# Splitting the second attention of a software-pipelined block into two stages, one period apart

### What is the reference?

```python
x = x + layernorm(attn(layernorm(x)))   # "A": 16 heads of 64; k and v pass a causal convolution of 4 taps and silu,
                                        # q and k an rms norm; scores get a decay; the output is gated by silu(x Wg)
x = x + layernorm(ffn(layernorm(x)))

def ffn(x):
    h = rms(x) * n1_w
    q, k, v = heads(h @ wq.T), heads(h @ wk.T), heads(h @ wv.T)      # 16 heads of 8
    q, k = rms(q) * qn_w, rms(k) * kn_w
    attn = softmax(causal(q @ k.T * 8 ** -0.5))
    ao = (attn @ v) @ wo.T;  ao[..., :32] = 0
    x = x + ao                                                        # "the second attention" ends here
    xf = rms(x) * n2_w
    wts = top2(softmax(xf @ gate_w.T))                                # 4 experts, 2 are kept
    moe = sum(wts[:, e] * expert_e(xf) for e in range(4));  moe[..., :32] = 0
    return x + moe
```

### What does the change do?

Stage B is split. The new stage "C" keeps its old period and holds the output projection of the first attention, the norm, the projections to queries, keys and values, and the pads, which are now turned and copied late in the period, behind the gate logits of the next block. The rest of B (scores, values, output, routing, first expert) moves one period later and E one more, so that there are 36 segments. The scores and values of the second attention no longer follow the pads: they stand in twos between the key and query projections of the first attention. The expert layers move from between the projections to between the turns of keys and queries. The query projections use work banks, the outputs of the second attention spare banks, and the last quarter of the value projection (v11) moves to the start of the next period. The two residuals x1 of successive blocks get a buffer each. The core of the diff (run lists of the engines: only the new ones):

```diff
+WORK = ([("A", "q00"), ("A", "k00"), ("A", "cum"), ("A", "k01"), ("A", "q01"), ("A", "k10"), ("C", "qk"), ("A", "q10"),
+         ("A", "k11"), ("A", "q11")]
+        + [("A", n) for n in ("kT0", "qT0", "kT1", "qT1", "kT2", "qT2")]
+        + [("B", "oB0"), ("B", "oB1"), ("A", "kT3"), ("A", "qT3"), ("B", "aT"), ("E", "down0"), ("E", "down1"),
+           ("B", "wo0"), ("B", "wo1"),
+           ("A", "g00"), ("A", "g01"), ("A", "g10"), ("A", "g11"), ("X", "xT"), ("X", "gate_logits"), ("C", "kpT"), ("C", "qpT"),
+           ("B", "xfT"),
            ("B", "route"), ("B", "e1a"), ("B", "e1b"), ("X", "v00"), ("X", "v01")])
-SPARE = [("A", "q00"), ("E", "e2a"), ("B", "attn_out"), ("E", "e3a"), ("E", "e2b"), ("B", "hT"), ("B", "qkv0"), ("B", "qkv1"),
-         ("A", "q01"), ("A", "q10"), ("A", "q11"), ("E", "e0"), ("X", "v10"), ("X", "v11")]
+SPARE = [("C", "attn_out"), ("B", "outB0"), ("C", "hT"), ("A", "v11"), ("B", "outB1"), ("C", "vv"), ("X", "v10")]
 ATTENTION = [("B", f"B{p}") for p in range(PAIRS)] + [("A", f"A{p}") for p in range(PAIRS)]
-SCORES = [("E", "e3b"), ("E", "e2c")] + ATTENTION + [("A", "yTa"), ("A", "yTb")]
+SCORES = (ATTENTION[:PAIRS] + [("E", n) for n in ("e2a", "e3a", "e0", "e2b", "e3b", "e2c")] + ATTENTION[PAIRS:]
+          + [("A", "yTa"), ("A", "yTb")])
 TURNED = ["kT0", "qT0", "kT1", "qT1", "kT2", "qT2", "kT3", "qT3", "yTa", "yTb"]
-BLOCKS_AHEAD = {"X": 2, "A": 1, "B": 0, "E": -1}
+BLOCKS_AHEAD = {"X": 2, "A": 1, "C": 0, "B": -1, "E": -2}
...
+            run(act, project_q("q00"), tanh_kg_of("k00"), attend_b(0, 1), tanh_kg_of("k01"), project_q("q01"), attend_b(2, 3),
+                ("C", copy_hT), tanh_kg_of("k10"), ("C", copy_qk), attend_b(4, 5), project_q("q10"),
+                ("B", lambda s: copy_outT_b(s, 0)), tanh_kg_of("k11"), project_q("q11"), attend_b(6, 7),
+                ("A", lambda s: tanh_of_v(s, 3)), ("E", fetch_gelu), gelu_of("e2a", h2a), gelu_of("e3a", h3a),
+                ("B", lambda s: copy_outT_b(s, 1)), turn("kT", k_turned, 0), gelu_of("e0", h0), turn("qT", q_turned, 0),
+                gelu_of("e2b", h2b), ("C", copy_v), turn("kT", k_turned, 1), gelu_of("e3b", h3b), turn("qT", q_turned, 1),
+                gelu_of("e2c", h2c), ("E", fetch_exp), turn("kT", k_turned, 2), turn("qT", q_turned, 2), attend_a(0),
+                turn("kT", k_turned, 3), attend_a(1), turn("qT", q_turned, 3), ("B", copy_aT), attend_a(2, 3),
+                ("B", keep_head), attend_a(4), tanh_kg_of("g00"), tanh_kg_of("g01"),
+                attend_a(5), tanh_kg_of("g10"), tanh_kg_of("g11"), ("X", copy_xT), attend_a(6),
+                ("X", gate), ("C", copy_k_pads), ("C", copy_q_pads), ("B", copy_xfT), attend_a(7), ("B", tanh_e1), ("B", route), ("B", hi_e1), ("B", keep),
+                v_unit(0), v_unit(1), v_unit(2), ("A", turned_y))
...
-                        dve.wait_ge(*multiplied(seg, f"A{PAIRS - 1}"))
-                    silu(seg, V_UNITS[n], tanh_a[:, n % 2, :], (tanh_v.sem, seg.of(tanh_v, n + 1)),
+                    block = "A" if n == 3 else "X"
+                    reader = segments[seg.n - 1] if n == 3 else seg
+                    if "A" in reader.offset:
+
+                        dve.wait_ge(*multiplied(reader, f"A{PAIRS - 1}"))
+                    silu(seg, V_UNITS[n], tanh_a[:, n % 2, :], (tanh_v.sem, seg.at(block, tanh_v, n + 1)),
                          vs[:, t, half * 8:half * 8 + 8, 0:DH])
-                return "X", stage
+                return "A" if n == 3 else "X", stage
...
+            run(dve, silu_kg("k00"), ("A", take_cum), sum_qk("q", 0, 0), ("E", route_weights), ("C", stats_of_o),
+                sum_qk("k", 0, 0), ("C", layernorm_o), ("C", stats_of_b), silu_kg("k01"), sum_qk("q", 0, 1),
+                ("C", layernorm_b), sum_qk("k", 0, 1), ("C", split_hT), silu_kg("k10"), ("C", root_b),
+                sum_qk("q", 1, 0), sum_qk("k", 1, 0), silu_kg("k11"), sum_qk("q", 1, 1), sum_qk("k", 1, 1), ("A", root_qk),
+                ("A", lambda s: scale_qk(s, 0)), silu_v(3), gelu_lo("e2a", h2a), turn("kT", k_turned, 0),
+                turn("qT", q_turned, 0), ("A", lambda s: scale_qk(s, 1)), gelu_lo("e3a", h3a), turn("kT", k_turned, 1),
+                turn("qT", q_turned, 1), gelu_lo("e2b", h2b), turn("kT", k_turned, 2), turn("qT", q_turned, 2),
+                ("B", outputs_b), turn("kT", k_turned, 3), turn("qT", q_turned, 3), gelu_lo("e0", h0), gelu_lo("e3b", h3b),
+                gelu_lo("e2c", h2c), copy(0), copy(1), ("E", lambda s: mix(s, (0, 1, 2, 3))), ("E", stats_of_out),
+                copy(2), ("X", stats_x), ("E", finish), ("B", residual_b), ("X", layernorm_x), ("C", pads), copy(3), ("C", first_norm),
+                silu_kg("g00"), silu_kg("g01"), ("B", normalize_b), copy(4), silu_kg("g10"), silu_kg("g11"),
+                ("X", split_xT), copy(5), ("X", gates), ("B", split_xfT), ("A", lambda s: sum_o(s, 0)), copy(6), ("B", route),
+                ("B", swiglu), ("A", lambda s: sum_o(s, 1)), copy(7), ("X", gates_log_first), ("A", lambda s: sum_o(s, 2)),
+                ("A", root_o), ("A", scale_o), silu_v(0), silu_v(1), silu_v(2), ("X", gates_log_rest), ("A", split_y))
...
-            def qkv_b(t):
+            def project_b(name, first, end):
                 def stage(seg):
-                    bank, full = take(seg, f"qkv{t}")
+                    bank, full = take(seg, name)
                     pe.wait_ge(*used(seg, "hT"))
-                    for a, b in PARTS:
-                        last = pe.matmul(bank[:, 0:3 * D], hT[:, a, t * P:(t + 1) * P], wqkv[:, b],
-                                         start=(a, b) == PARTS[0], stop=(a, b) == PARTS[-1])
+                    width = end - first
+                    for t in range(TT):
+                        for a, b in PARTS:
+                            last = pe.matmul(bank[:, t * width:(t + 1) * width], hT[:, a, t * P:(t + 1) * P],
+                                             wqkv[:, b, first:end], start=(a, b) == PARTS[0], stop=(a, b) == PARTS[-1])
                     last.then_inc(full, 1)
-                return "B", stage
+                return "C", stage
...
             def scores_b(seg, p):
                 slot, n = score_ring.place(seg, f"B{p}")
                 if p == 0:
-                    pe.wait_ge(*used(seg, "kpT"))
-                    pe.wait_ge(q_spread.sem, seg.of(q_spread, 1))
-                if p == 2:
-                    pe.wait_ge(*used(seg, "qpT"))
+                    pe.wait_ge(*used(segments[seg.n - 1], "kpT"))
...
             def values_b(seg, g):
                 if g == 0:
-                    wait_used(pe, seg, [name for block, name in SPARE if block in seg.offset and block != "X"])
-                    pe.wait_ge(o_copied.sem, seg.at("B", o_copied, PAIRS))
+                    pe.wait_ge(*used(segments[seg.n - 1], "vv"))
+                name = f"outB{g // 2}"
+                bank, full = take(seg, name) if g % 2 == 0 else (work_of(seg, name)[0], work_filled[place(seg, name)[0]])
                 kept = []
...
             def turn_values_b(seg):
                 for t in range(TT):
                     bank, full = take(seg, f"oB{t}")
-                    pe.wait_ge(outT_b_ready.sem, seg.of(outT_b_ready, 2))
+                    wait_used(pe, seg, ["outB0", "outB1"])
...
+            run(pe, project_a("q00", "k00"), ("A", cumulate), scores_of_b(0, 1), ("C", output_a), project_a("k01", "q01"),
+                scores_of_b(2, 3), values_of_b(0), taps_of("k10", 0, 2), ("C", turn_h), taps_of("k10", 2, 4),
+                project_b("qk", 0, 2 * D), scores_of_b(4, 5), values_of_b(1), project_a("q10", "k11", "q11"),
+                scores_of_b(6, 7), project_v(3), values_of_b(2), on_x("e2a", l1), on_x("e3a", e3d, P), values_of_b(3),
+                k_unit(0), on_x("e0", up0), q_unit(0), deeper("e2b", l2, "e2a", h2a), project_b("vv", 2 * D, 3 * D),
+                k_unit(1), deeper("e3b", e3u, "e3a", h3a), q_unit(1), deeper("e2c", l3, "e2b", h2b), k_unit(2), q_unit(2),
+                attend_a(0), ("B", turn_values_b), k_unit(3), attend_a(1), q_unit(3), ("B", turn_out), attend_a(2),
+                ("E", experts_down), attend_a(3), ("B", output_b), attend_a(4), project_a("g00", "g01"),
+                attend_a(5), project_a("g10", "g11"), ("X", turn_x), attend_a(6), ("X", gate_logits), ("C", turn_pads), ("B", turn_xf),
+                attend_a(7), ("B", route), gate_of_x("e1a", up1), gate_of_x("e1b", up2), attend_a(8),
+                project_v(0), project_v(1), project_v(2), ("A", turn_y))
```

More of the change, by code:

```diff
@@ L209, in build @@
         sso, v_o, a_o, y_o, r_o = (sb(f"root_o{i}", [P, TT, H]) for i in range(5))
-        x1 = sb("x1", [P, TT, D])
+        x1s = [sb(f"x1_{i}", [P, TT, D]) for i in range(2)]
         x1_keep = sb("x1_keep", [P, TT, D])
@@ L221, in build @@
         qk = flow_b[:, 2:4].rearrange("p t (a h d) -> p t a h d", a=2, h=HB)
-        gelu32 = [region(2)[:, 1024 + 2 * i * T:1024 + 2 * (i + 1) * T] for i in (0, 1, 0, 1)]
```

(88 more changed lines are left out.)

70 lines of the change are left out of this document (21 added, 49 removed), and 2 rows, old and new, of the table WORK.

### Where does the old version spend its time?

One profiled execution on the slowest core, in us unless ns is written; L12 is line 12 of the kernel. 1 busy time (PEld: TensorE's weight loads), 2 busy tenths in 40 slices (PEclk: granted clock), 3 DMA queues, 4 the chain that ended last, 5 costly groups with the idle time before them and its releaser, 6 DMA issues. The chain is left out here.

```text
span 3300.4 us, 59809 instructions
## 1 busy us (share of the span) xinstructions
PE 2754.4 (83%) x21888; PEld 1805.8 (55%) x21888; DVE 2298.5 (70%) x5922; ACT 1517.3 (46%) x2720; POOL 1209.5 (37%) x1761
## 2 busy tenths in 40 slices
PE   0788888888888888888888888888888888888875
PEld 0455556555556555556555556555556555556553
DVE  5567776767776767767767777777767667777664
ACT  0345544455544455544445544545544445544443
POOL 2333433343333343434343434333334333434331
PEclk9889988898888889989888889989989889989887
DMA  3111101111101111101111101111101111101110
GB/s 109 45 43 42 33 19 45 42 45 45 30 19 45 43 45 45 39 9 45 43 45 45 36 13 45 43 45 45 42 9 43 43 45 45 42 10 42 42 43 4
DMA packets 125114, 128.43 MB, mean 39 GB/s; under 512 B 30484, under 2 KB 111768, under 8 KB 124568
## 3 DMA queue, kind: packets, MB, share of 16 engines
q1 hardware_dynamic: 100248, 74.22, 8.1%
q0 software_dynamic: 24576, 50.38, 5.7%
HBM read 18.85 MB, written 4.98 MB: 7 GB/s over the span
## 5 line engine op out<-in xcount | busy, mean ns | idle before, releaser
L802 ACT ACTIVATE probs<-scores 128x768 f32<-128x768 f32 x512 | 410.8, 810 | 366.8 <-PE scores L1538 236.9
L763 ACT ACTIVATE tanh_a<-work 128x512 f32<-128x512 f32 x256 | 152.9, 597 | 463.9 <-PE work L1462 462.4
L1462 PE MATMUL work<-w_k,xh 128*128 128x512 f16 x1024 | 305.5, 380 | 0.0
L1536 PE MATMUL scores<-arena 128*128 128x256 f16 (+1 forms) x1024 | 260.4, 264 | 0.0
L1099 DVE SCALAR_TENSOR_TENSOR arena<-tanh_a,work 128x512 f32<-128x512 f32 x256 | 171.9, 682 | 116.3 <-ACT tanh_a L763 115.0
L1634 PE MATMUL scores<-mask,identb 128*128 128x384 bf16 x512 | 175.1, 436 | 92.6 <-ACT kTb L860 91.9
L1537 PE MATMUL scores<-q,k 70*128 70x256 f16 (+3 forms) x1024 | 249.8, 265 | 0.0
L693 POOL DMA_DIRECT2D q<-o_sb x128 | 70.0, 547 | 428.0 <-ACT o_sb L792 428.0
L1150 DVE TENSOR_TENSOR arena<-work,arena 128x512 f16<-128x512 f32 x128 | 88.2, 689 | 197.7 <-ACT arena L786 195.6
L1552 PE MATMUL pv<-vs,probs 128*128 128x65 f32 x1024 | 220.2, 300 | 0.0
L1551 PE MATMUL pv<-vs,probs 128*128 128x65 f32 x1024 | 218.8, 299 | 1.4 <-ACT probs L802 1.4
(11 more groups left out here) (327 smaller groups left out, 7235.5 us busy)
## 6 DMA issues: line engine op xcount, KB each, us to landing
arena<-arena SPq DMA_DIRECT2D x512, 64.0 KB, 2.6
arena<-o_sb POOLq DMA_DIRECT2D x512, 64.0 KB, 2.5
k<-arena SPq DMA_DIRECT2D x256, 64.0 KB, 2.6
q<-o_sb POOLq DMA_DIRECT2D x256, 64.0 KB, 2.4
x_load<-in_L_attn_x SPq DMA_DIRECT2D x32, 128.0 KB, 2.1
x_keep<-in_L_attn_x SPq DMA_DIRECT2D x32, 128.0 KB, 2.1
out<-x_keep SPq DMA_DIRECT2D x32, 128.0 KB, 1.8
arena<-in_L_attn_kconv_w SPq DMA_DIRECT2D x1, 2048.0 KB
```

Source lines behind the costliest of these rows:

```text
L763: act.activation(tanh_a[:, n % 2, :], bank[:], ACT.Tanh, scale=0.5).then_inc(tanh_kg.sem, 1)
L802: act.activation(probs[kept][:], score_banks[slot][:, :, 0:3 * P], ACT.Exp).then_inc(scores_read[slot], 1)
L1462: last = pe.matmul(out_ap, lhs(a, j), rhs(b, j), start=start and n == 0, stop=stop and n == total - 1)
L1536: pe.matmul(dst, k1[:, i, p, keys], q1[:, i, p, toks], start=True, stop=False)
```

### What were the times without the change?

| | before |
|---|---|
| median of 3 runs | 3297.29 us (3288.96 to 3297.96) |
| profiled execution | 3302.2 us, span 3300.4 us |
| PE / PEld busy | 2754.4 us (83%) / 1805.8 us (55%) |
| DVE / ACT / POOL busy | 2298.5 us (70%) / 1517.3 us (46%) / 1209.5 us (37%) |
| mean granted TensorE clock | 0.896 of full speed |
| DMA | 128.43 MB, mean 39 GB/s |
| a period | the same wait of TensorE starts its matmul at 1675.11 us and at 3156.23 us, 15 periods later: 98.74 us each |
| one Gelu of 128x512 (ACT, two per layer) | 0.60 us |
| one copy of a turned unit (ACT) | 0.59 us (keys), 0.84 us (queries) |
| one pair of scaling products (DVE, 2 x 128x1024) | 2.36 us |

### What did the forecast say?

TensorE was taken to bound the 98.7 us period; 15.8 us removed, less added waits, left about 8 us a period, 250 us over 31 periods, against about 25 us for the extra segment: 3080 us, between 2990 and 3210.

### What happened to the run time?

The kernel now needs 6.6% more time.

The changed kernel takes 3513.68 us (median of 4 runs, 3507.19 to 3518.86) against 3297.34 us before (median of 4 runs): ratio 1.0661, 95% interval 1.0635 to 1.0687. It is slower by about 216 us, where 3080 us had been predicted.

What follows compares the result with a forecast made beforehand.

Steps and rivals of the forecast that it cites:

- the scaling products ahead of e3b: Turns and experts: the second pair of scaling products (2.36 us) stands ahead of an expert's second layer; 3 us a period added.
- The wait for the pads: Second attention: TensorE's wait for the copied pads goes outright, being ready a period earlier; 3.0 us a period removed.
- the pads' copies stand ahead of xf's copy on ScalarE: At the turned expert input, whose copy comes behind the copies of the pads: 1 us a period added.
- The wait for the residual: Ahead of the gate projections: one more attention step removes nearly all of this wait; 2.6 us a period.
- The lower clock: Behind the waits for pads and residual, TensorE regains full clock: 3.4 us and 3.4 us a period removed.
- The waits at the turns ahead of the first attention: Small waits at the turns go, with expert layers between the turns: about 2.4 us a period removed.
- The strongest way to the other side: Turns and experts: lists interlock, four or five waits each cost 3.4 us of lower clock; 3325 us, chance of slower 0.12.
- The extra segment: At the kernel's end: costs about 25 us net of a shorter filling, between nothing and 39.6 us.
- a fixed price of clock per wait: New stretch of turns and experts, in the slower case: each wait is followed by lower clock at 3.4 us a time.

Runs made afterwards that it cites:

- e2b: Not a run: an expert's hidden layer in the changed kernel, kept as two f16 numbers; TensorE waits 2.63 us for its low part.
- a faster one: The changed kernel with two hidden layers' low parts made early on VectorE and the turned pads copied before the gate's exponential on ScalarE: 3187.83 us, ratio 0.9685.

### Why was the prediction wrong?

**The main cause.** The largest single loss is in the stretch where the turns of keys and queries and the expert layers alternate. VectorE's new list makes the low parts of the hidden layers e3a and e2b late there. (A hidden layer is kept as two f16 numbers, and TensorE needs both for the next layer; the low one is made by VectorE.) Both stand behind the second pair of scaling products (2.35 us), and e2b's also behind the turned queries. TensorE waits 2.63 us for each, and its clock is 0.73 over the 16.15 us of that stretch. With those two instructions alone moved ahead in VectorE's list, the kernel took 3295.53 us instead of 3513.68, a ratio to the kernel before of 1.0002 (0.9988 to 1.0016): this one term is as large as the whole slowdown. It isn't the only loss against the forecast, as the list below shows.

The first wait is e3a's low part behind the products. The second comes through the fixed orders of two engines: ScalarE has e3b's gelus ahead of the copy of the next turned queries, and VectorE has its half of these queries ahead of e2b's low part, so VectorE is idle for 2.60 us while e2b's low part, whose input had been ready for 6.2 us (from 1649.20 to 1655.43 us), stands next in its list. The Trainium skill says of ScalarE, VectorE and GpSimd that their queues are strictly first in, first out ("PSUM — Partial Sum Buffer", section "Engine vs sequencer instructions"); the trace agrees, with these 2.60 us of idle time ahead of work that was ready. The second wait does not follow from the first: from the start of e3b the way through its gelus, the copy, VectorE's half and the low part takes 4.68 us, whenever e3b starts, and TensorE has 2.05 us of work in that time. By these times it would stay at about 2.6 us if e3a's low part alone were early. That is an estimate; neither was moved alone.

**The step that failed.** The prediction had seen the scaling products ahead of e3b, and put 3 us a period on the stretch of turns and experts for them. Moving the low parts out from behind them shortened the steady period by 7.2 us (106.05 to 98.87 us). So this term was priced at less than half: the delay by the products is right in size (2.63 us), and the second wait of 2.63 us and the lower clock over the stretch were not counted. The forecast was 8 us a period less and the result is 7.3 us more, 15 us apart; this term is 4 of them. The others are below.

**Where the rest of the expected gain went.** With the low parts moved, the kernel is level with the one before, 215 us above the predicted 3080. The other terms that did not come true:

- The wait for the pads (the second attention's keys and queries, spread out and turned) was said to go outright. It went from ahead of the scores (3.0 us a period) and came back at 2.3 us ahead of the turn of xf, the input of the experts. The pads and xf share the two work banks, and ScalarE copied the pads behind the gate's exponential, which waits for VectorE. With the pads' copies ahead of the exponential, and nothing else changed, the kernel took 3394.59 us, 119 us less. The prediction had seen only that the pads' copies stand ahead of xf's copy on ScalarE, and priced that at 1 us; the exponential ahead of both, and the bank that the turn of xf takes over from the pads, it left out.
- The wait for the residual, whose sum frees the work banks ahead of the gate projections, was said to go nearly whole, for one more attention step hides it. It stayed at 2.5 us. The norm statistics of the next block had been moved behind the mixing of the experts, and GpSimd's list makes that block's root first, so that the root for the output, and the residual behind it, came later. VectorE waits 2.06 us for that root, and 0.27 us in the kernel before:

```profile
1679.41 0.60 DVE L1399 TENSOR_SCALAR xf<-x,mv_f,fx 128x128 f32<-128x128 f32 x2 [2.06 <-POOL fx L599]
```

```profile
1706.51 0.60 DVE L1388 TENSOR_SCALAR xf<-x,mv_f,fx 128x128 f32<-128x128 f32 x2 [0.27 <-POOL fx L597]
```

That delay eats most of the step of about 2.2 us. With the old order of the steps put back alone the kernel took 3563.18 us, 50 us more, so the step did hide its part. With the statistics moved back (together with a new place of the normalization of x2, on top of the low parts moved and the pads' copies put first) the wait fell to 0.3 us and the kernel took 58 us less, 3130.06 us. TensorE's idle time in a period hardly changed in that step (12.0 and 11.9 us), for the wait at the gate logits' bank grew; the gain is matmuls at a higher clock.

- The turn of xn, the normed input of the next block, stands directly behind the last gate projection now, and waits up to 3.7 us where it waited 1.2 before. This was not seen at all. It could not be removed by moving the wait's last releaser: with the gating of the last two projections ahead of the normalization of x2 on VectorE, the wait moved to the gate logits, and the time stayed at 3517.67 us. (The normalization took 4.03 us instead of 2.10 there, which is part of the reason.) From the first gate projection to the turn of xn it is 9.05 us in the changed kernel, and 9.04 to 9.05 us also with the low parts moved, whether TensorE's clock was high or low in between. VectorE's work from the residual on sets it: it is without a gap but for 1.09 us of waiting for a root from GpSimd. What a shorter list there would bring wasn't tried.
- The lower clock was to give back 6.8 us a period. The mean clock fell from 0.896 to 0.875: TensorE waits 18.4 us of a period instead of 13.4, and one stretch of 16.5 us from the turn of xn on runs wholly at the lower of the two levels. Its matmuls take 14.2 us there, so at the full clock they would take about 7 us less (an estimate). In this stretch matmuls of 256 columns take 0.42 us where they take 0.27 us at the full clock. The clock is also where most of the later gains came from: from the kernel with the low parts moved (3295.53 us, mean clock 0.892) to the one with the pads' copies and VectorE's list at the gates changed as well (3130.06 us, 0.942) a period got 6.1 us shorter, and only 0.7 us of that was idle time. No run shows why the clock rose with these edits.

**What held.** The scores and values of the second attention cost no waits between the projections: 32.10 us at full clock, 30.26 us busy. The waits at the turns ahead of the first attention shrank from 2.5 to 1.7 us a period, where 2.4 us were to go. With the low parts, the pads and VectorE's list at the gates changed, the split took 3130.06 us, 5% less than the kernel before and 50 us above the prediction. That does not make the sum right: the terms are others, and the last of these edits puts VectorE's list into an order that neither kernel had. Whether any of them would also speed up the kernel before was not tried, so how much of the 5% is the split's own is not shown. The strongest way to the other side had been named, four or five waits in the new stretch of turns and experts with the lower clock behind each, at 3325 us, with a chance of 12% for a slower kernel. It came in kind and was priced too low: two long waits stood in that stretch, and the others at the gate projections, the turn of xn and the turn of xf.

The extra segment was to cost 25 us net of a shorter filling. It cost less. From the last matmul of the cumulated gates to the end it is 206.6 us in the changed kernel and 196.1 with the low parts moved, against 172.7 before, so the draining is 34 and 23 us longer; the filling is 17 us shorter in both. Net that is 17 and 7 us.

### What carries over to other kernels?

When engines run fixed lists, price a moved stage by following each handoff through every list it passes, not by the work in the stretch: an instruction whose input was ready for 6.2 us still came late, because what stood ahead of it in its list waited for another engine, and that for a third. Put the small instruction that feeds another engine ahead of the long one that doesn't, and check which readers must free a bank before the next writer in the ring.

In these runs one wait reappeared at the next handoff when its last releaser was moved, and the time stayed; two others went and took their time with them. The waits alone didn't tell which would be which, only the runs did, and the slower kernel was three moved entries away from a faster one (3187.83 us against 3297.34).

### What did the runs show of the hardware that was not expected?

In these runs the clock did not follow from a single wait. Ahead of the same gate projections TensorE waited 2.46 us in the changed kernel and went on at full speed; with the low parts moved it waited 2.29 us and went on at half. TensorE's timeline of the changed kernel:

```profile
1680.70 0.61 PE L1472 MATMUL work<-w_g,xh 128*128 128x512 f16 x2 [2.46 <-DVE x L1289]
1681.14 0.38 PE L1472 MATMUL work<-w_g,xl 128*128 128x512 f16 x1
```

With the low parts moved:

```profile
1683.61 1.03 PE L1472 MATMUL work<-w_g,xh 128*128 128x512 f16 x2 [2.29 <-DVE x L1289]
1684.44 0.63 PE L1472 MATMUL work<-w_g,xl 128*128 128x512 f16 x1
```

Two matmuls of 512 columns advance the third by 0.44 us in the first case and by 0.83 us in the second. The Trainium skill gives 215.7 ns from start to start at the full and 426.7 ns at the lower clock for 512 columns ("TensorE: Matmul & The Clock Gate", section "Wait — 56ns, not 53.3ns?"); the trace agrees, with 0.22 and 0.42 us. So a fixed price of clock per wait, as the prediction used, doesn't hold here.

The normalization of x2 (two instructions of VectorE) took 2.10 us a pair in the changed kernel; in the kernel of 3130.06 us, where it stands behind the low part of xn, it took 4.03 us. VectorE and GpSimd of that run:

```profile
1696.27 4.03 DVE L1297 TENSOR_SCALAR xf<-x,xf 128x128 f32<-128x128 f32 x2 [1.09 <-POOL xf L599]
```

```profile
1696.19 1.90 POOL L644 TENSOR_TENSOR arena<-o_sb 128x1024 f32<-128x1024 f32 x1
1698.05 2.17 POOL L656 TENSOR_TENSOR arena<-o_sb,arena 128x1024 f32<-128x1024 f32 x1
```

A single one takes 0.28 us as the median of the changed kernel, and 1.91 us as the median of that run. The two long ones run beside GpSimd's products, from 1696.19 to 1700.22 us, and end with them. That is a likely reason why moving the normalization only moved the wait behind it. The Trainium skill says that VectorE in its two-port mode and GpSimd hold a shared pair of ports in turn, each for a whole instruction ("SBUF — State Buffer", section "SBUF: two separate sides"); these rows fit that, but no run here shows the mode of these instructions or took GpSimd's products away.
